# TensorE sums the nine taps of one row in every second chunk of a dynamic convolution

## The chip, the cores and the metric

One core of one Trainium2 chip. The metric is the device time of one execution in microseconds; three runs are shown, and one further execution was profiled. Engines are called TensorE (PE), VectorE (DVE), ScalarE (ACT), GpSimd (POOL) and SyncE (SP); SP, ACT and POOL also issue DMAs.

## What is computed

The reference has two stages over x of shape (4, 64, 64, 128). The second, a graph-attention gate over 524288 edges with a mixture of four experts, is not touched by the change. The first, cut to what matters:

```python
xn = (x - mean_c(x)) / sqrt(var_c(x) + 1e-6)
r = relu(batch_norm(xn @ Wr + br))                   # 128 -> 32
w = (r @ Ws + bs).reshape(B, H, W, 16, 1, 9)          # 9 taps for each of 16 groups
xi = xn @ Wi + bi
patches = stack of the 9 shifted copies of pad(xi), reshaped to (B, H, W, 16, 8, 9)
x = x + sum(w * patches, axis=-1).reshape(B, H, W, 128)
```

The last line is what matters here: for every pixel, 1152 products (128 channels by 9 taps) and 128 sums of nine.

## The kernel before

The order in time is convolution, key sort with the experts beside it, edge passes with gathers by GpSimd, and a last mix of the experts' outputs.

**The convolution** takes two images at a time: partitions hold the 64 columns of both, and a chunk is four image rows (512 pixels). There are 32 chunks, 16 for each pair of images. Each engine has its own program, written out by hand; loops go over pairs of chunks (u = 0 even, u = 1 odd), with the first and last chunks of each half unrolled. All order between engines is by counting semaphores. Step i of the engines works on different chunks:

- VectorE, `conv_step` (L1379): on chunk i. For each row r of four, `products` (L1366) multiplies 1152 values of xi with their weights into a buffer `prod` of two slots (L1370), and `reduction` (L1375) sums each nine taps into `inv` (L1376). Between them stand small parts of the two layer norms: the reciprocal for chunk i-1's second norm (`inverse(1, i-1)`, L1360), which waits for ScalarE's root, directly after the products of row 0; its shift (L1363); the statistics of chunk i+3. At the end L1413 adds `inv` to `xb` (x itself), and statistics of the sum follow; `conv_done` tells it. The step begins with a wait for the first row of chunk i+2's xi part that it needs (`xi_ready`) and for its weights.
- ScalarE, `chunk_copies` (L1126), in this order: second root of chunk i-1 (L1093, waits for `conv_done`), weight copies of i+1 (L1087), first norm of i+2 (L1108), second norm of i-1 (L1117), xnT copy of i+2 (L1064), first root of i+3 (L1058), token copy of i-1 (L1101), then of chunk i+2 the rT copy (L1070), the xiT copy (L1073) and four xi copies (L1079), and the node copy of i-1 (L1123).
- TensorE, `chunk_products` (L964): transposes of chunk i+2 (L918), token transposes of i-1 (L952), then `conv_products(i+2)` (L921): the rT product (L926), the xi product (L928), four weight products (L935, wait for the rT copy), twelve transposes of xiT (L944, wait for the xiT copy), and last `node_products(i-1)` (L955) into bank 7.
- SyncE (L560) loads x and stores the sum and the transposed tokens; the x2 stores wait for `conv_done`. After step 27 it loads the edge list.

PSUM has eight banks of 512 f32: 0 for transposes and the xi product, 1 for the rT product, 2 and 3 for the weights, 4 and 5 for xi, 6 for the tokens, 7 for the node products.

Of the kernel before, what the change touches and what calls it, by code (L numbers as in the profile page):

```python
# [25 lines left out]
F32 = mybir.dt.float32  # L26
# [3 lines left out]
ALU = mybir.AluOpType  # L30
ACT = mybir.ActivationFunctionType
AX = mybir.AxisListType

P = 128
NB, NY, NX, C = 4, 64, 64, 128
# [19 lines left out]
KK, GROUPS = 9, 16  # L55
TAPS = KK * C
# [4 lines left out]
NODE = ROW + HEADS  # L61
# [13 lines left out]
ROWS = 4  # L75
CHUNKS = NY // ROWS
# [22 lines left out]
def some(n):  # L99

    return not isinstance(n, int) or n > 0


def metaformer_block(nc, x, Wr, br, gamma, beta, mean, var, Ws, bs, Wi, bi,
# [3 lines left out]
    with ctx:  # L108
        def sb(name, shape, dt=F32, where=ctx):
            return where.enter_context(nc.sbuf_tensor("sb_" + name, shape, dt))  # L110
# [4 lines left out]
        def sem(name):  # L115
            return ctx.enter_context(nc.semaphore(name))
# [23 lines left out]
        ident = sb("ident", [P, P])  # L140
# [78 lines left out]
        bank = [ctx.enter_context(nc.psum_tensor(f"bank{i}", [P, 512], F32)) for i in range(8)]  # L219


        early = ExitStack()
        xi = sb("xi", [P, (NY + 2) * 3 * C], F32, early)
        xa = sb("xa", [P, 2, ROWS, C], F32, early)
        xb = sb("xb", [P, 2, ROWS, C], F32, early)
# [2 lines left out]
        xiT = sb("xiT", [C, ROWS, P + 4], F32, early)  # L228
        rT = sb("rT", [CR + 1, 2, TOK], F32, early)
        wv = sb("wv", [P, 2, ROWS, KK * GROUPS], F32, early)  # L230
        prod2 = sb("prod", [P, 2 * TAPS], F32, early)
        prod = prod2[:, :]
        inv = sb("inv", [P, ROWS, C], F32, early)
        tn = sb("tn", [P, ROWS, C], F32, early)
        tnT = sb("tnT", [C, 2, TOK], F32, early)
# [83 lines left out]
        def sems(names):  # L319
            return [sem(n) for n in names.split()]  # L320
# [15 lines left out]
        win_placed, win_in = (sems(f"{n}0 {n}1") for n in ("win_placed", "win_in"))  # L336
        (stats1, root1, scaled1, normed1, turned1, xnT_ready, r_psum, rT_ready, xi_psum, xi_ready,
         w_psum, w_ready, conv_done, root2, scaled2, normed2, turned2, tnT_ready,
         node_psum, node_ready, mapped, mapped_ready) = sems(
            "stats1 root1 scaled1 normed1 turned1 xnT_ready r_psum rT_ready xi_psum xi_ready "  # L340
            "w_psum w_ready conv_done root2 scaled2 normed2 turned2 tnT_ready "
            "node_psum node_ready mapped mapped_ready")
        xa_in, xb_in, x2_out, tnT_out = (sems(f"{n}0 {n}1") for n in
                                         ("xa_in", "xb_in", "x2_out", "tnT_out"))
        (node_stored, node_back, last_in, ends_ready, total_in, ends_turned, sinks_turned, counted,
# [123 lines left out]
        def more(i, n):  # L469

            return not isinstance(i, int) or i + n < PAIRS * CHUNKS
# [52 lines left out]
                step(q, c // 2, c % 2)  # L524

        halfway, all_chunks = CHUNKS // 2, CHUNKS
        zero_stores = COLS[0] * (HEADS + ST) // (ZERO_PARTS * 1024)

        def by_expert(b):
# [380 lines left out]
        def _(pe):  # L910
            pe.wait_ge(consts_made, CONSTS)

            def turn_conv(i, u):
                pe.wait_ge(normed1, i + 1)
                if some(i):
                    pe.wait_ge(xnT_ready, i)
                for r in range(ROWS):
                    last = pe.transpose(bank[0][:, r * P:(r + 1) * P], xn[:, u, r], ident[:, :])  # L918
                last.then_inc(turned1, 1)

            def conv_products(i, u):  # L921

                pe.wait_ge(xnT_ready, i + 1)
                if some(i):
                    pe.wait_ge(rT_ready, i)
                pe.matmul(bank[1][0:CR, :], wr[:, :], xnT[:, u, :, 2:P + 2],  # L926
                          start=TR, stop=TR).then_inc(r_psum, 1)
                pe.matmul(bank[0][:, :], wi[:, :], xnT[:, u, :, 2:P + 2], start=TR, stop=TR).then_inc(mapped, 1)  # L928

                pe.wait_ge(rT_ready, i + 1)  # L930
                if some(i):
                    pe.wait_ge(w_ready, i)
                for r in range(ROWS):
                    po = bank[2 + r // 2][:, r % 2 * KK * GROUPS:(r % 2 + 1) * KK * GROUPS]
                    last = pe.matmul(po, rT[:, u, r * P:(r + 1) * P], ws[:, :], start=TR, stop=TR)  # L935
                last.then_inc(w_psum, 1)

                pe.wait_ge(mapped_ready, i + 1)
                for r in range(ROWS):
                    po = bank[4 + r % 2]  # L940
                    if some(ROWS * i + r - 1):
                        pe.wait_ge(xi_ready, ROWS * i + r - 1)
                    for j in range(3):
                        last = pe.transpose(po[:, j * C:(j + 1) * C], xiT[:, r, 2 * j:2 * j + P], ident[:, :])  # L944
                    last.then_inc(xi_psum, 1)

            def turn_tokens(i):
                pe.wait_ge(normed2, i + 1)
                if some(i):
                    pe.wait_ge(tnT_ready, i)  # L950
                for r in range(ROWS):
                    last = pe.transpose(bank[6][:, r * P:(r + 1) * P], tn[:, r], ident[:, :])  # L952
                last.then_inc(turned2, 1)

            def node_products(i, u):  # L955
                pe.wait_ge(tnT_ready, i + 1)
                if some(i):
                    pe.wait_ge(node_ready, i)
                for r in range(ROWS):
                    last = pe.matmul(bank[7][:, r * NODE:(r + 1) * NODE], tnT[:, u, r * P:(r + 1) * P],  # L960
                                     wgat[:, :], start=TR, stop=TR)
                last.then_inc(node_psum, 1)

            def chunk_products(q, c2, u):  # L964
                i = CHUNKS * q + 2 * c2 + u
                if more(i, 2):
                    turn_conv(i + 2, u)
                if some(i):
                    turn_tokens(i - 1)
                if more(i, 2):  # L970
                    conv_products(i + 2, u)
                if some(i):
                    node_products(i - 1, 1 - u)

# [53 lines left out]
            for n in range(EXCHANGES * LISTS):  # L1028
                exchange(n)
                if n == EXCHANGES - 1:  # L1030
                    pe.wait_ge(ends_ready, 1)
                    pe.wait_ge(act_placed, parts_before(n + 1))
                    for a in (0, 1):
                        last = pe.transpose(bank[0][:, a * P:(a + 1) * P], ends[:, 0, 1 - a:P + 1 - a], ident[:, :])
# [11 lines left out]
        def _(act):  # L1046
# [74 lines left out]
            def node_copies(i):  # L1121
                act.wait_ge(node_psum, i + 1)
                act.activation(node[:, ds(ROWS * i, ROWS)].rearrange("p r f -> p (r f)"),  # L1123
                               bank[7][:, 0:ROWS * NODE], ACT.Copy).then_inc(node_ready, 1)

            def chunk_copies(q, c2, u):  # L1126
                c, i, turn = 2 * c2 + u, CHUNKS * q + 2 * c2 + u, CHUNKS // 2 * q + c2
# [147 lines left out]
            for q in range(ROUTES):  # L1275
# [9 lines left out]
                with act.Fori(q * per, (q + 1) * per) as g4:  # L1285
                    for b in range(4):
                        act.wait_ge(tokens_in[b], 32 * (g4 + 1))
                        for e in range(SCALED):
                            for r in range(ROWS):
                                y = by_expert(b)[:, r, e]  # L1290
                                last = act.activation(y, y, ACT.Copy,
                                                      scale=gate[:, ds(ROWS * (4 * g4 + b) + r, 1), e])
# [5 lines left out]
        def _(dve):  # L1298
# [64 lines left out]
                dve.scalar_tensor_tensor(out=shift[:, k], in0=mv[:, k, :, 0], scalar=-1.0, in1=rstd[:, k],  # L1363
                                         op0=ALU.mult, op1=ALU.mult).then_inc((scaled1, scaled2)[k], 1)

            def products(c, u, r):  # L1366

                patch = xi[:, ds((ROWS * c + r) * 3 * C, TAPS)]
                to = prod[:, r % 2 * TAPS:(r % 2 + 1) * TAPS]
                return dve.tensor_tensor(to.rearrange("p (g f k) -> p g f k", g=GROUPS, k=KK),  # L1370
                                         patch.rearrange("p (g f k) -> p g f k", g=GROUPS, k=KK),
                                         over(wv[:, u, r].rearrange("p (g k) -> p g k", k=KK), C // GROUPS, 2),
                                         ALU.mult)

            def reduction(r):  # L1375
                dve.tensor_reduce(inv[:, r], prod[:, r % 2 * TAPS:(r % 2 + 1) * TAPS].rearrange("p (o k) -> p o k", k=KK),  # L1376
                                  AX.X, ALU.add)

            def conv_step(q, c2, u):  # L1379


                c, i, turn = 2 * c2 + u, CHUNKS * q + 2 * c2 + u, CHUNKS // 2 * q + c2

                dve.wait_ge(xi_ready, ROWS * (i + 1) + (1 if more(i, 1) else 0))
                dve.wait_ge(w_ready, i + 1)
                products(c, u, 0)
                if some(i):
                    inverse(1, i - 1)
                flush()
                if some(i):  # L1390
                    shifts(1)
                reduction(0)
                products(c, u, 1)
                if more(i, 3):
                    dve.wait_ge(xa_in[1 - u], 32 * (turn + 2 + u))
                    sums(0, xa[:, 1 - u])
                flush()  # L1397
                if more(i, 3):
                    moments(0, stats1)
                reduction(1)  # L1400
                products(c, u, 2)
                flush()  # L1402
                reduction(2)
                products(c, u, 3)
                if more(i, 3):
                    inverse(0, i + 3)
                flush()  # L1407
                reduction(3)
                if more(i, 3):
                    shifts(0)  # L1410
                flush()
                dve.wait_ge(xb_in[u], 32 * (turn + 1))
                dve.tensor_tensor(xb[:, u], xb[:, u], inv[:, :], ALU.add)  # L1413
                flush()
                sums(1, xb[:, u])
                flush()
                moments(1, conv_done)
# [214 lines left out]
            for k in range(3):  # L1632
                last = dve.tensor_copy(b2_parts[:, k], left)
# [666 lines left out]
```

## Time and profile before

| | us |
|---|---|
| runs (3) | 2764.04, 2764.35, 2765.87 |
| median | 2764.35 |
| profiled execution, its own time | 2762.23 |
| its span, first to last instruction | 2760.4 |
| VectorE busy in the span | 2189.7 |
| ScalarE busy | 795.8 |
| TensorE busy | 925.0 |
| GpSimd busy | 1259.9 |
| convolution stage, from VectorE's first product | 35.8 to about 500 |

Times in views of the trace are counted from the span's start. "Idle before" is the time an engine stood still ahead of an instruction, with what ended it. A TensorE product of f32 operands shows as two matmul records, each with its weight load (PEld). The granted clock is TensorE's, as a share of 2.4 GHz; it has two levels here, 0.50 and 1.00. A stretch's mean lies between.

### The profile page before, as it was taken

To read this page: it belongs to the slowest core of one execution; us is meant where nothing else is said; L and a number is where in the kernel's file an instruction comes from. 1 tells how busy PE (TensorE), PEld (TensorE's weight loads), DVE (VectorE), ACT (ScalarE), POOL (GpSimd) and SP (SyncE) were. 2 spreads that over 40 slices of the span, in tenths; PEclk is the share of its full clock that TensorE was granted. 3 is DMA by queue.
4 is the path that set the end of the run, shared out by engine and by line. 5 is a ranking of instruction groups with operands and counts; after the bars stand their busy time and mean duration, and the time that the engine had idled before them with its cause. 6 is when DMAs were issued, how large, how long until landed. Compare 5 with 4: busy or idle time off the path is not lost.

```text
span 2760.4 us, 21366 instructions
## 1 busy us (share of the span) xinstructions
PE 925.0 (34%) x4419; PEld 598.3 (22%) x4419; DVE 2189.7 (79%) x4219; ACT 795.8 (29%) x1656; POOL 1259.9 (46%) x1230
## 2 busy tenths in 40 slices
PE   5666666499421100983445532250000000000000
PEld 2333333266211100652323322230000000000000
DVE  5999999999989989999889999996634313832888
ACT  4556555244111000442423432231100000000444
POOL 0000000000000065777777777777777777736740
PEclk8777777699755555996777766675555555555555
DMA  2222324992000010331322313124212122343676
GB/s 64 72 70 71 84 75 182 332 100 76 35 0 0 9 23 15 87 87 23 59 58 46 63 35 48 28 57 46 37 20 25 21 19 15 47 44 84 198 254 218
DMA packets 257820, 195.03 MB, mean 71 GB/s; under 512 B 101706, under 2 KB 207547, under 8 KB 257341
## 3 DMA queue, kind: packets, MB, share of 16 engines
q1 hardware_dynamic: 189724, 114.20, 18.2%
q0 software_dynamic: 44544, 37.27, 8.2%
q10 hardware_dynamic: 23458, 42.60, 4.9%
q14 instruction: 70, 0.57, 0.1%
q8 instruction: 24, 0.39, 0.1%
HBM read 94.50 MB, written 99.73 MB: 70 GB/s over the span
## 4 chain that ended last, share of the span: by engine, by line
POOL 40%; DVE 25%; issue 15%; DVEq 13%; DMA 3%; PE 2%; ACT 1%; SPq 0%; ACTq 0%; POOLq 0%
POOL sb_rows_g L779 37%; DVE sb_xi L1676 5%; DVE sb_xi L1669 3%; DVE sb_inv L1376 2%; DVEq L1407 2%; DVEq L1685 2%; DVEq L1397 2%; DVE sb_hid_y L1511 2%; DVE sb_stats L1349 2%; DVE sb_y_new L2257 1%; DVE sb_xi L1724 1%; DVE sb_prod L1370 1%; DVEq L1402 1%; DVE sb_xi L1701 1%; DVE sb_y_new L2264 1%
## 5 line engine op out<-in xcount | busy, mean ns | idle before, releaser
L779 POOL DMA_INDIRECT sb_rows_g<-scr_node,sb_srcs x1024 | 1054.5, 1030 | 312.1 <-issue 311.8
L1676 DVE TENSOR_TENSOR sb_xi<-sb_xi 128x128 f32<-128x128 f32 (+4 forms) x744 | 374.0, 568 | 27.0 <-ACT sb_xi L1174 16.2
L1000 PE MATMUL bank<-sb_ident,sb_xi 128*128 128x128 f32 x448 | 93.6, 383 | 523.4 <-DVE sb_xi L1676 283.9
L1021 PE MATMUL bank<-sb_w,sb_hid_y 128*128 128x128 f32 x2048 | 262.6, 281 | 0.0
L1011 PE MATMUL bank<-sb_tnT_in,sb_w 128*128 128x512 f32 x512 | 234.3, 610 | 56.6 <-DVE sb_sinks L1876 32.7
L1021 PEld LDWEIGHTS bank<-sb_w,sb_hid_y 128*128 128x128 f32 x2048 | 238.2, 191 | 29.0 <-issue 29.0
L779 POOL DMA_INDIRECT sb_hid_y<-scr_level,sb_row_at x8 | 7.8, 973 | 504.9 <-DVE sb_row_at L1435 502.8
L1669 DVE TENSOR_TENSOR sb_xi<-sb_xi 128x768 f32<-128x768 f32 (+3 forms) x232 | 219.4, 946 | 14.4 <-issue 0.9
L1197 ACT ACTIVATE sb_hid_y<-bank,sb_b1c 128x512 f32<-128x512 f32 x256 | 164.4, 690 | 226.8 <-PE bank L1011 224.7
L1670 DVE TENSOR_TENSOR sb_xi<-sb_xi 128x768 f32<-128x768 f32 (+3 forms) x232 | 218.3, 941 | 0.0
L775 POOL DMA_DIRECT2D scr_adst_at_starts<-sb_zeros x1 | 1.0, 1012 | 466.2 <-DMA sb_xi<-in_L_ffn_edge_index 466.2
L1000 PEld LDWEIGHTS bank<-sb_ident,sb_xi 128*128 128x128 f32 x448 | 77.2, 200 | 538.2 <-DVE sb_xi L1676 289.8
L1370 DVE TENSOR_TENSOR sb_prod<-sb_xi,sb_wv 128x1152 f32<-128x1152 f32 x128 | 172.7, 1349 | 17.6 <-ACT sb_xi L1079 12.9
L1042 PE MATMUL bank<-sb_ident,sb_sinks 128*128 128x128 f32 x1 | 0.5, 477 | 530.3 <-DVE sb_sinks L2150 530.3
L1376 DVE TENSOR_REDUCE sb_inv<-sb_prod 128x128 f32<-128x1152 f32 x128 | 172.0, 1344 | 5.0
L2020 DVE TENSOR_TENSOR sb_score<-sb_rows_g,sb_df 128x256 f32<-128x256 f32 x16 | 10.9, 682 | 189.3 <-DMA sb_rows_g<-scr_node,sb_srcs 188.5
L1227 ACT ACTIVATE bank<-sb_drop 128x256 f32<-128x256 f32 x16 | 6.2, 387 | 533.0 <-DVE sb_drop L2047 533.0
L779 POOL DMA_INDIRECT sb_agg<-scr_state,sb_posi x128 | 132.0, 1031 | 44.7 <-issue 38.7
L1205 ACT ACTIVATE sb_y_new<-bank 128x512 f32<-128x512 f32 x128 | 76.4, 597 | 243.0 <-PE bank L1021 243.0
L1701 DVE TENSOR_TENSOR sb_xi<-sb_xi 128x512 f32<-128x512 f32 (+1 forms) x212 | 127.6, 643 | 15.7 <-ACT sb_xi L1179 6.5
L1011 PEld LDWEIGHTS bank<-sb_tnT_in,sb_w 128*128 128x128 f32 x512 | 96.7, 196 | 172.9 <-issue 109.3
L1042 PEld LDWEIGHTS bank<-sb_ident,sb_sinks 128*128 128x128 f32 x1 | 0.2, 183 | 530.5 <-DVE sb_sinks L2150 530.5
(339 smaller groups left out, 2179.6 us busy)
## 6 DMA issues: line engine op xcount, KB each, us to landing
scr_expert_out<-sb_y_new ACTq DMA_DIRECT2D x64, 512.0 KB, 3.8
sb_y_in<-scr_expert_out SPq DMA_DIRECT2D x32, 1024.0 KB, 6.9
scr_state<-sb_zeros POOLq DMA_DIRECT2D x6, 3072.0 KB, 41.1
sb_rows_g<-scr_node,sb_srcs POOLq DMA_INDIRECT x1024
scr_state<-sb_state SPq DMA_DIRECT2D x16, 768.0 KB, 6.2
scr_tnT<-sb_tnT SPq DMA_DIRECT2D x34, 256.0 KB, 2.0
sb_tnT_in<-scr_tnT ACTq DMA_DIRECT2D x34, 256.0 KB, 2.7
sb_xa<-in_x SPq DMA_DIRECT2D x64, 128.0 KB, 2.5
```

The costliest lines, as they stand in the source:

```text
L779: pool.indirect_dma_start(to, None, table, bass.IndirectOffsetOnAxis(ap=index, axis=0), **kw).then_inc(s, 16)
L1000: last = pe.transpose(bank[b][:, m * P:(m + 1) * P], src[:, (4 * b + m) * P:(4 * b + m + 1) * P], ident[:, :])
L1011: pe.matmul(bank[n % 4][:, :], w1[:, e, a * P:(a + 1) * P], tnT_in[:, u], start=TR, stop=TR).then_inc(hid_psum, 1)
L1021: last = pe.matmul(po[:, e * C:(e + 1) * C], hid[u][:, 2 * e + a, r * P:(r + 1) * P], w2[:, e, a], start=FA, stop=e == EXPERTS - 1 and a == 1)
L1197: act.activation(hid[v][:, n], bank[n % 4][:, :], ACT.Gelu, bias=b1c[:, n // 2, n % 2:n % 2 + 1]).then_inc(hid_ready, 1)
L1205: act.activation(y_new[:, v, r], y_bank(v, r)[:, :], ACT.Copy).then_inc(y_taken, 1)
L1370: return dve.tensor_tensor(to.rearrange("p (g f k) -> p g f k", g=GROUPS, k=KK), patch.rearrange("p (g f k) -> p g f k", g=GROUPS, k=KK), ...
L1376: dve.tensor_reduce(inv[:, r], prod[:, r % 2 * TAPS:(r % 2 + 1) * TAPS].rearrange("p (o k) -> p o k", k=KK), AX.X, ALU.add)
L1669: dve.tensor_tensor(vb[:, :, 0], va[:, :, 0], va[:, :, 1], ALU.max if down else ALU.min)
L1670: last = dve.tensor_tensor(vb[:, :, 1], va[:, :, 0], va[:, :, 1], ALU.min if down else ALU.max)
L1676: last = dve.tensor_tensor(vb[:, :, d, :, c], va[:, :, d, :, 0], va[:, :, d, :, 1], ALU.min if c == d else ALU.max)
L1701: dve.tensor_tensor(to, slots(x), slots(y), op)
```

## The change

In even chunks (u = 0) the products of row 0 go to a third slot of `prod`. TensorE then adds the nine taps: nine products of the identity with every ninth element of the slot, accumulated in bank 7 (`sum_row`). It stands in `conv_products(i + 2)` between the xi product and the weight products, or alone where there is no chunk i+2. VectorE leaves out the row-0 reduction, adds rows 1 to 3 of `inv` to `xb` in one instruction, and row 0 from bank 7 in another. The node products move from bank 7 to bank 1, which the rT product uses too, with a wait on each side.

```diff
-        prod2 = sb("prod", [P, 2 * TAPS], F32, early)
+        prod2 = sb("prod", [P, 3 * TAPS], F32, early)
...
+        def prod_of(r, on_pe):
+            slot = 2 if r == 0 and on_pe else r % 2
+            return prod[:, slot * TAPS:(slot + 1) * TAPS]
+
+        def summed_rows(q, c2, u):
+            return CHUNKS // 2 * q + c2 + 1 if u == 0 else None
...
+            def sum_row(turn):
+                if turn is None:
+                    return
+                pe.wait_ge(row_weighed, turn)
+                taps = prod_of(0, True).rearrange("p (o k) -> p o k", k=KK)
+                for k in range(KK):
+                    last = pe.matmul(bank[7][:, 0:C], ident[:, :], taps[:, :, k], start=k == 0, stop=k == KK - 1)
+                last.then_inc(row_summed, 1)
+
-            def conv_products(i, u):
+            def conv_products(i, u, turn=None):
                 pe.wait_ge(xnT_ready, i + 1)
                 if some(i):
                     pe.wait_ge(rT_ready, i)
+                if some(i - 3):
+                    pe.wait_ge(node_ready, i - 3)
                 pe.matmul(bank[1][0:CR, :], wr[:, :], xnT[:, u, :, 2:P + 2],
                           start=TR, stop=TR).then_inc(r_psum, 1)
                 pe.matmul(bank[0][:, :], wi[:, :], xnT[:, u, :, 2:P + 2], start=TR, stop=TR).then_inc(mapped, 1)
+                sum_row(turn)
 
                 pe.wait_ge(rT_ready, i + 1)
...
+                if more(i, 3):
+                    pe.wait_ge(rT_ready, i + 4)
                 for r in range(ROWS):
-                    last = pe.matmul(bank[7][:, r * NODE:(r + 1) * NODE], tnT[:, u, r * P:(r + 1) * P],
+                    last = pe.matmul(bank[1][:, r * NODE:(r + 1) * NODE], tnT[:, u, r * P:(r + 1) * P],
...
                 if more(i, 2):
-                    conv_products(i + 2, u)
+                    conv_products(i + 2, u, summed_rows(q, c2, u))
+                else:
+                    sum_row(summed_rows(q, c2, u))
...
-                               bank[7][:, 0:ROWS * NODE], ACT.Copy).then_inc(node_ready, 1)
+                               bank[1][:, 0:ROWS * NODE], ACT.Copy).then_inc(node_ready, 1)
...
-                products(c, u, 0)
+                on_pe = summed_rows(q, c2, u) is not None
+                last = products(c, u, 0, on_pe)
+                if on_pe:
+                    last.then_inc(row_weighed, 1)
...
-                reduction(0)
+                if not on_pe:
+                    reduction(0)
                 products(c, u, 1)
...
-                dve.tensor_tensor(xb[:, u], xb[:, u], inv[:, :], ALU.add)
+                if on_pe:
+                    dve.tensor_tensor(xb[:, u, 1:], xb[:, u, 1:], inv[:, 1:], ALU.add)
+                    dve.wait_ge(row_summed, summed_rows(q, c2, u))
+                    dve.tensor_tensor(xb[:, u, 0], xb[:, u, 0], bank[7][:, 0:C], ALU.add)
+                else:
+                    dve.tensor_tensor(xb[:, u], xb[:, u], inv[:, :], ALU.add)
```

## Rows read from the trace of the kernel before

**Rows 1.** The page, part 1: busy time, share of the span and instructions.

```profile
PE 925.0 (34%) x4419; PEld 598.3 (22%) x4419; DVE 2189.7 (79%) x4219; ACT 795.8 (29%) x1656; POOL 1259.9 (46%) x1230
```

**Rows 2.** Busy time of the engines in three stretches.

```profile
core 0: us, PE busy (x) PEld busy (x) DVE busy (x) ACT busy (x) POOL busy (x), PEclk, DMA share, GB/s
...
200.00:300.00 100.00, 63.50 (x280) 36.83 (x280) 95.23 (x201) 59.59 (x145) 0.00 (x0) 0.74 0.23 73
...
53.60:67.00 13.40, 11.67 (x36) 7.29 (x36) 11.84 (x27) 6.34 (x16) 0.00 (x0) 0.50 0.25 80
...
336.90:342.20 5.30, 4.13 (x29) 3.23 (x28) 4.86 (x7) 2.68 (x6) 0.00 (x0) 1.00 0.36 107
```

**Rows 3.** Timeline of VectorE (start us, us): first products of chunks 4 and 28.

```profile
94.94 1.36 DVE L1370 TENSOR_TENSOR sb_prod<-sb_xi,sb_wv 128x1152 f32<-128x1152 f32 x1 [0.48 <-issue]
...
446.51 1.36 DVE L1370 TENSOR_TENSOR sb_prod<-sb_xi,sb_wv 128x1152 f32<-128x1152 f32 x1
```

**Rows 4.** Waits from 94 to 447 us: total, times, longest.

```profile
ACT sb_sd L1093 <- DVE sb_mv L1353: 41.3, 25, 2.6
```

**Rows 5.** Timeline of VectorE in steps 20 and 21.

```profile
330.62 1.35 DVE L1376 TENSOR_REDUCE sb_inv<-sb_prod 128x128 f32<-128x1152 f32 x1
331.89 1.35 DVE L1370 TENSOR_TENSOR sb_prod<-sb_xi,sb_wv 128x1152 f32<-128x1152 f32 x1
...
344.96 0.17 DVE L1360 RECIPROCAL sb_rstd<-sb_sd 128x4 f32<-128x4 f32 x1
```

**Rows 6.** VectorE's groups by shape: count, busy us, mean ns, idle before.

```profile
L1413 DVE TENSOR_TENSOR sb_xb<-sb_xb,sb_inv 128x512 f32<-128x512 f32 x24 | 16.6, 692 | 4.0 <-issue 2.7
...
L1676 DVE TENSOR_TENSOR sb_xi<-sb_xi 128x384 f32<-128x384 f32 x40 | 19.6, 553 | 0.7
...
L1676 DVE TENSOR_TENSOR sb_xi<-sb_xi 128x128 f32<-128x128 f32 x132 | 29.9, 295 | 5.1 <-ACT sb_xi L1174 3.8
...
L1993 DVE TENSOR_TENSOR sb_new<-sb_hot,bank 128x1024 f32<-128x1024 f32 x64 | 78.2, 1221 | 4.8
...
L1676 DVE TENSOR_TENSOR sb_xi<-sb_xi 128x1024 f32<-128x1024 f32 x60 | 72.7, 1276 | 1.1
```

**Rows 7.** Timeline of ScalarE: step 20 from 328.63, and the root of step 22.

```profile
328.63 0.30 ACT L1093 ACTIVATE sb_sd<-sb_mv,sb_eps 128x4 f32<-128x4 f32 x1 [1.02 <-DVE sb_mv L1353]
...
335.71 0.77 ACT L1070 ACTIVATE sb_rT<-bank,sb_bn 32x512 f32<-32x512 f32 x1 [0.42 <-PE bank L926]
...
341.69 0.25 ACT L1123 ACTIVATE sb_node<-bank 128x96 f32 x1 [0.31 <-PE bank L960]
...
358.12 0.30 ACT L1093 ACTIVATE sb_sd<-sb_mv,sb_eps 128x4 f32<-128x4 f32 x1 [1.81 <-DVE sb_mv L1353]
```

**Rows 8.** Timeline of TensorE: xi products of steps 8 and 20, weight products of 20.

```profile
160.25 2.08 PE L928 MATMUL bank<-sb_xnT,sb_wi 128*128 128x512 f32 x2
...
335.60 1.71 PE L928 MATMUL bank<-sb_xnT,sb_wi 128*128 128x512 f32 x2
337.24 1.24 PE L935 MATMUL bank<-sb_ws,sb_rT 33*128 33x144 f32 x8
```

**Rows 9.** Timeline at the start of step 2.

```profile
66.18 0.25 ACT L1123 ACTIVATE sb_node<-bank 128x96 f32<-128x96 f32 x1 [1.04 <-PE bank L960]
66.36 0.30 ACT L1093 ACTIVATE sb_sd<-sb_mv,sb_eps 128x4 f32<-128x4 f32 x1
...
66.79 0.18 DVE L1360 RECIPROCAL sb_rstd<-sb_sd 128x4 f32<-128x4 f32 x1 [0.92 <-ACT sb_sd L1093]
```

**Rows 10.** Timeline of TensorE in the expert stage.

```profile
560.15 7.03 PE L1011 MATMUL bank<-sb_tnT_in,sb_w 128*128 128x512 f32 x16
...
568.36 2.05 PE L1021 MATMUL bank<-sb_w,sb_hid_y 128*128 128x128 f32 x16
```

**Rows 11.** VectorE's groups by shape in the edge passes: operand steps of 80, 4 and 16 bytes.

```profile
L2020 DVE TENSOR_TENSOR sb_score<-sb_rows_g,sb_df 128x256 f32<-128x256 f32 x16 | 10.9, 682 | 189.3 <-DMA sb_rows_g<-scr_node,sb_srcs 188.5
...
L2015 DVE TENSOR_TENSOR sb_df<-sb_df,sb_afar 128x256 f32<-128x256 f32 x16 | 6.8, 426 | 1.2
...
L2008 DVE COPY sb_dch_h<-sb_dch 128x256 f32<-128x256 f32 x16 | 6.6, 413 | 1.7 <-issue 0.8
```

More of the change, by code:

```diff
@@ L338, in metaformer_block @@
          w_psum, w_ready, conv_done, root2, scaled2, normed2, turned2, tnT_ready,
-         node_psum, node_ready, mapped, mapped_ready) = sems(
+         node_psum, node_ready, mapped, mapped_ready, row_weighed,
+         row_summed) = sems(
             "stats1 root1 scaled1 normed1 turned1 xnT_ready r_psum rT_ready xi_psum xi_ready "
             "w_psum w_ready conv_done root2 scaled2 normed2 turned2 tnT_ready "
-            "node_psum node_ready mapped mapped_ready")
+            "node_psum node_ready mapped mapped_ready row_weighed row_summed")
         xa_in, xb_in, x2_out, tnT_out = (sems(f"{n}0 {n}1") for n in
@@ L1364, in shifts, with products @@
                                          op0=ALU.mult, op1=ALU.mult).then_inc((scaled1, scaled2)[k], 1)
-            def products(c, u, r):
+            def products(c, u, r, on_pe=False):
                 patch = xi[:, ds((ROWS * c + r) * 3 * C, TAPS)]
-                to = prod[:, r % 2 * TAPS:(r % 2 + 1) * TAPS]
+                to = prod_of(r, on_pe)
                 return dve.tensor_tensor(to.rearrange("p (g f k) -> p g f k", g=GROUPS, k=KK),
```

## The prediction

> **What bounds the kernel now.** I read the page first: VectorE is busy for 2189.7 us of the span, 79% [rows 1]. Then the stretches: in the steady part of the convolution, 200 to 300 us, VectorE works 95.2 us in 100 and TensorE 63.5, at a mean granted clock of 0.74 [rows 2]. So the convolution stage (36 to 500 us) is VectorE's, and what comes behind it (the key sort) begins on VectorE too, so I take a shift of this stage to reach the end one for one. Chunk 4 starts at 94.94 us and chunk 28 at 446.51 [rows 3]: 24 chunks in 351.57 us, 14.65 us each, **29.30 us for a pair** of an even and an odd one. Third, the waits of that stretch: ScalarE waits 41.3 us in 25 times for VectorE's moments before its second root [rows 4], 1.65 us a chunk. This is the number to look at: ScalarE runs its list in order, with TensorE inside it, and the list takes about 14.65 - 1.65 = **13.0 us of each 14.65**. VectorE is the bound, but a second chain lies 1.65 us behind it.
>
> **What is removed and added on VectorE.** In 16 of 32 chunks the row-0 reduction goes: from its start at 330.62 to the next product at 331.89 is 1.27 us [rows 5]. The sum over 128x512 (692 ns) becomes one over 128x384 and one over 128x128; such sums in the sort take 553 and 295 ns, 156 ns more together [rows 6]. The small one reads PSUM; a 128x1024 product with a PSUM operand took 1221 ns and one of the same size without 1276 [rows 6], so I charge nothing for PSUM; the waits are semaphores set long before. Saved: 1.27 - 0.16 = 1.11 us an even chunk, **17.8 us in all if nothing else moves**.
>
> **What costs nothing, and its cover.** The taps are ready: TensorE's token transposes of the same step wait for a shift that VectorE computes after the row-0 products, and the sum stands behind them. The two waits that come with the node products' move to bank 1 ask for things that TensorE has already waited for in the same pass, because ScalarE's list is in order (node copy of chunk i-2 before the xnT copy of chunk i+2; the rT copy of chunk i+2 before its weight products). No DMA is added or moved in its queue; SyncE's x2 stores follow VectorE as before. Without these covers each wait would cost at most the 0.25 us node copy or the 0.77 us rT copy [rows 7].
>
> **What is added on TensorE, and where it stands.** Nine f32 identity products of 128 columns. Other f32 products of this kernel leave two matmul records each, so 18 records. They stand between the xi product (L928) and the weight products (L935) of the chunk two ahead. In step 20 the xi product begins at 335.60 and takes 1.71 us, the weight products follow at 337.24 at once [rows 8]. ScalarE's xi copies, node copy and next root all lie behind. So their length S lengthens the ScalarE/TensorE list of an even step in full: nothing waits there that could hide it.
>
> What an S does: the list of an odd step cannot start before that of the even one is through, and VectorE needs its first result (the root) for the reciprocal behind the row-0 product. The trace has this case once. TensorE ran at 0.50 from 53.6 to 67 us [rows 2]; the node copy came only at 66.18, the root at 66.36, and the reciprocal at 66.79, after 0.92 us of idling for ScalarE [rows 9]. From it I take: root 0.18 us after the node copy's start (0.07 before its end), reciprocal 0.43 after the root's start. From the odd step's reciprocal at 344.96 [rows 5] to the next even root at 358.12 [rows 7] VectorE needs 13.16 us, unchanged. The loop is then 13.0 + S - 0.07 + 0.43 + 13.16 = **26.5 + S for a pair**, against 29.30 before and 28.2 (29.30 - 1.11) if VectorE alone bounds. So the gain is whole up to S = 1.7, gone at **S = 2.8**, and from there each us of S costs 1 us a pair. Step 20 itself: list 328.63 to 341.94 [rows 7], 13.3 us, break-even 2.5. There are 15 such pairs (steps 0 to 28; step 30 has the sum but no products behind it and gains 1 us).
>
> **How long is S?** The nearest row by shape: 16 records of 128x128 f32 products in 2.05 us, 128 ns each, in the expert stage [rows 10]. That is the low end, 18 x 0.128 = 2.3 us, at the high level of the clock (1.00, 2.4 GHz), which in step 20 holds from 336.9 to 342.2 [rows 2]. But there the moving operand lies element after element; here it is every ninth f32, 36 bytes apart. No TensorE row has such a step. VectorE rows have: 128x256 with one operand at a step of 80 bytes (L2020) 682 ns, a like product without it (L2015) 426 ns, a copy at a step of 16 bytes (L2008) 413 ns [rows 11]. So a step of 16 bytes is free and one of 80 doubles the time per element, by 1.0 ns to about 2.0. TensorE at the high level takes 16 records of 512 columns in 7.03 us [rows 10], 0.86 ns a column; an element each 2.0 ns would make a record 128 x 2.0 = 0.26 us, S = 4.7, the high end. I take the doubling, as the row with a like operand has it: 128 x 0.86 = 110 ns more, 238 ns a record, **S = 4.3 us**. At the low level (0.50) records of 128 columns would cost about twice 128 ns anyway, which is the same 4.6.
>
> The Trainium skill ("SBUF — State Buffer", Specifications) says that SBUF is read in 16-byte lines, needs two or more hits in a line for full bandwidth, and that every change of line is penalised. By that rule the 36-byte step is slow on TensorE too, and the change loses; VectorE's 682 against 426 ns agrees [rows 11]; without it S is 2.3 and the change is near zero. The terms above stand on the rows alone.
>
> **The sum.** 15 x (4.3 - 2.8) = 22.5 us lost, 1 us won in step 30: +21.5 us. The profiled execution took 2762.2 us, 2.1 below the median of 2764.35; put on the median it is **2786 us**.
>
> **Rivals.**
> - *Plain pace* (S about 2.4: low end, and now and then the first records before the clock has risen). For it: f32 products take their columns slowly already, 0.86 ns each [rows 10], which may leave room for a slow read. Against: 0.86 is still less than the 1.0 to 2.0 ns that a VectorE element costs [rows 11]. 15 x (2.4 - 2.8) - 1 = -7; but steps with a short list can't gain more than 1.11 and those with a long one lose, so -5: 2759 us. VectorE waits at the reciprocal for much of what it saved.
> - *TensorE stays warm*, the one on the other side (not slower). Place: the stretch from the even step's last node product to the next transposes, where the clock falls today. If the added matmuls keep the high level over it, the rT and xi products of the next lists run at the high level: the xi product, 2.08 us in a low case [rows 8], goes at 16 records in 7.03 us when warm [rows 10], so 0.9 for its two, and the rT product saves as much; with half of that, 1.2 us off each list, the break-even S rises from 2.8 to about 4.0, and it decides where S stays under 2.9, for then the whole 17.8 us come out: 2746 to 2750 us. Against it: the first steps had short gaps too and ran at 0.50 for 13.4 us with TensorE busy 11.67 of them [rows 2].
> - *Far slower reads*: if each record reads the taps twice, S is near 9 and the loop 35.5: +93 us. Nothing in the rows speaks for it but that the price isn't shown.
> That the sum isn't made, or is made in chunks where it isn't read, is excluded by the code: its turns are counted on both sides.
>
> **How the numbers follow.** Doubled read 0.48 (2786, its own range 2769 to 2796 for S of 3.2 to 4.8), plain pace 0.28 (2759), warm clock 0.16 (2748), far slower 0.08 (over 2800). The range reaches from within the warm case to a little over S = 4.8: 2752 to 2800, leaving out most of the far case and half of the warm one. A measurement of this kernel can tell about 0.2%, 5.5 us, from no change. Faster by more: the warm case and 0.12 of the plain one, 0.28. Within: the rest of the plain one and the low edge of the doubled one, 0.20. Slower: 0.52.
>
> **What would show it.** In the profile after: the 18 new records of an even step should take 4.3 us (2.3 if plain); the reciprocal (L1360) should show idle time put down to ScalarE's root in odd steps, about 1.2 us each, and the row-0 product idle time for the xi copies (L1079); ScalarE's 41.3 us before the root should be gone in front of odd steps. The pair should be near 30.8 us. The forecast is wrong if new records come at 128 ns, if the granted clock of the stage rises far above 0.74, or if reciprocal and product don't wait.

## The result, and the profile after

The changed kernel takes **2784.52 us** (median of 3 runs, 2783.79 to 2785.44), against 2764.35 before: 1.0072 times the time, interval 1.0049 to 1.0095. It is slower, by 20 us. The profiled execution took 2785.44 us with a span of 2783.6, 23.2 more than before.

Part 1 of the page after: VectorE lost 15.5 us of work and TensorE gained 66.9 [rows 1].

```profile
PE 991.9 (36%) x4707; PEld 657.7 (24%) x4707; DVE 2174.2 (78%) x4219; ACT 796.8 (29%) x1656; POOL 1260.8 (45%) x1230
```

The timeline after: first the row-0 products that open chunks 4 and 28, with their rows between them left out, and in the middle one pair, the even step from 342.54 us and the odd one from 359.84 (L1120 is ScalarE's second root, L928 the transposes, L948 the rT product, L950 the xi product, L938 the new sum, L958 the weight products, L1397 the products of a row, L1387 the reciprocal, L1150 the node copy).

```profile
start us, us, engine line op out<-in xcount [idle before <-releaser]
97.53 1.36 DVE L1397 TENSOR_TENSOR sb_prod<-sb_xi,sb_wv 128x1152 f32<-128x1152 f32 x1 [0.48 <-issue]
...
342.54 0.30 ACT L1120 ACTIVATE sb_sd<-sb_mv,sb_eps 128x4 f32<-128x4 f32 x1 [0.36 <-DVE sb_mv L1380]
...
345.09 1.11 PE L928 MATMUL bank<-sb_ident,sb_xn 128*128 128x128 f32 x4 [3.31 <-ACT sb_xn L1135]
...
347.67 1.92 PE L948 MATMUL bank<-sb_xnT,sb_wr 128*32 128x512 f32 x2
...
349.51 1.65 PE L950 MATMUL bank<-sb_xnT,sb_wi 128*128 128x512 f32 x2
...
351.00 4.31 PE L938 MATMUL bank<-sb_prod,sb_ident 128*128 128x128 f32 x18
...
354.15 0.56 DVE L1445 TENSOR_TENSOR sb_xb<-sb_xb,sb_inv 128x384 f32<-128x384 f32 x1 [0.18 <-issue]
355.24 1.03 PEld L958 LDWEIGHTS bank<-sb_ws,sb_rT 33*128 33x128 f32 x8 [0.36 <-issue]
...
355.35 0.29 DVE L1447 TENSOR_TENSOR sb_xb<-sb_xb,bank 128x128 f32<-128x128 f32 x1 [0.64 <-PE bank L938]
...
357.94 1.36 DVE L1397 TENSOR_TENSOR sb_prod<-sb_xi,sb_wv 128x1152 f32<-128x1152 f32 x1 [0.91 <-ACT sb_xi L1106]
...
359.69 0.25 ACT L1150 ACTIVATE sb_node<-bank 128x96 f32 x1 [0.31 <-PE bank L985]
359.84 0.29 ACT L1120 ACTIVATE sb_sd<-sb_mv,sb_eps 128x4 f32<-128x4 f32 x1
...
360.16 0.18 DVE L1387 RECIPROCAL sb_rstd<-sb_sd 128x4 f32<-128x4 f32 x1 [0.86 <-ACT sb_sd L1120]
...
373.33 0.30 ACT L1120 ACTIVATE sb_sd<-sb_mv,sb_eps 128x4 f32<-128x4 f32 x1 [0.39 <-DVE sb_mv L1380]
...
465.49 1.36 DVE L1397 TENSOR_TENSOR sb_prod<-sb_xi,sb_wv 128x1152 f32<-128x1152 f32 x1
```

What is to be seen: chunks 4 to 28 take 465.49 - 97.53 = 367.96 us, **30.66 us a pair** against 29.30 [rows 3]. That is 16.4 of the 23.2 us of span; 2.6 are lost before chunk 4 (97.53 against 94.94 [rows 3]) and the last 4.2 behind chunk 28. The 18 new records take 4.31 us and stand on TensorE directly in front of the weight products. ScalarE's list of the even step runs from the root at 342.54 to the end of the node copy at 359.94, 17.4 us; the next root follows at 359.84, and VectorE's reciprocal, which needs it, has idled 0.86 us. From there VectorE needs 373.33 - 360.16 = 13.17 us to the next even root.

The waits after, from 94 to 447 us (engine, what waited, for whom: us in total, times, longest):

```profile
DVE sb_rstd L1387 <- ACT sb_sd L1120: 9.6, 11, 0.9
DVE sb_xb L1447 <- PE bank L938: 9.0, 11, 1.5
DVE sb_prod L1397 <- ACT sb_xi L1106: 8.4, 11, 0.9
...
ACT sb_sd L1120 <- DVE sb_mv L1380: 5.5, 12, 0.7
```

ScalarE's wait before the root, 41.3 us in 25 times before [rows 4], has shrunk to 5.5 us in 12. In its place VectorE waits three times in each pair: for the sum itself, for the xi copies and for the root. VectorE lost work and gained waits. In the even step the bound has passed to the list of ScalarE and TensorE, the chain of their work from one second root to the node copy; in the odd step it is still VectorE, with its 13.17 us.

The windows after show TensorE's granted clock over the same pair:

```profile
core 0: us, PE busy (x) PEld busy (x) DVE busy (x) ACT busy (x) POOL busy (x), PEclk, DMA share, GB/s
...
343.80:350.60 6.80, 5.09 (x12) 2.19 (x13) 6.58 (x15) 4.84 (x12) 0.00 (x0) 0.50 0.23 77
350.60:360.80 10.20, 8.43 (x48) 6.91 (x46) 7.32 (x19) 3.54 (x10) 0.00 (x0) 1.00 0.26 77
360.80:367.60 6.80, 4.87 (x11) 2.11 (x12) 6.65 (x13) 5.13 (x12) 0.00 (x0) 0.50 0.10 39
```

It is at 0.50 (1.2 GHz) from the pause ahead of each step's transposes on, so the rT product and most of the xi product run at the low level, and it is at 1.00 (2.4 GHz) for the sum and what follows. This becomes important below.

### The profile page after: what moved, and what is told of

Its sections match the earlier page's. It is cut to its first block, busy times and chain, and to the rows that moved or that the text cites. A ratio compares the mean times of both kernels' runs of the same rounds, so it can differ in the third digit from the quotient of the medians.

```text
span 2783.6 us, 21954 instructions
## 1 busy us (share of the span) xinstructions
PE 991.9 (36%) x4707; PEld 657.7 (24%) x4707; DVE 2174.2 (78%) x4219; ACT 796.8 (29%) x1656; POOL 1260.8 (45%) x1230
## 4 chain that ended last, share of the span: by engine, by line
POOL 39%; DVE 22%; issue 15%; DVEq 10%; PE 7%; ACT 3%; DMA 3%; ACTq 0%; POOLq 0%; SPq 0%
POOL sb_rows_g L789 36%; DVE sb_xi L1712 4%; DVE sb_xi L1705 3%; PE bank L938 2%; DVEq L1721 2%; DVE sb_hid_y L1547 2%; DVE sb_inv L1403 2%; DVE sb_y_new L2293 1%; DVEq L1438 1%; DVE sb_xi L1760 1%; PE bank L948 1%; DVEq L1428 1%; DVE sb_xi L1737 1%; DVE sb_y_new L2300 1%; DVE sb_stats L1376 1%
## 5 line engine op out<-in xcount | busy, mean ns | idle before, releaser
L1397 DVE TENSOR_TENSOR sb_prod<-sb_xi,sb_wv 128x1152 f32<-128x1152 f32 x128 | 172.9, 1351 | 28.6 <-ACT sb_xi L1106 24.3
L1403 DVE TENSOR_REDUCE sb_inv<-sb_prod 128x128 f32<-128x1152 f32 x112 | 150.5, 1344 | 4.9
```

## The experiments

The theory: the list of ScalarE and TensorE grows by the length S of the sum, S is 4.3 us because of the 36-byte step, and a pair takes the even list plus VectorE's 13.2 us behind it. Ten kernels; for each, the lists are measured in its trace from the start of ScalarE's second root to the end of the node copy, as the mean of the 11 even and the 11 odd steps of chunks 6 to 27, and the pair is the mean from chunk 4 to chunk 28. The time is a median, but lists and pair come from the one profiled execution; that took 2776.45 us in e1 and 2786.41 in e3, 7.4 below and 7.7 above their medians, so these two pairs fit the times beside them to about 0.5 us only (7.4 us over 16 pairs). Each ratio is to the kernel before, run on the same chip.

| kernel | S us | even list | odd list | pair | time us | ratio, interval |
|---|---|---|---|---|---|---|
| before | none | 13.1 | 12.9 | 29.30 | 2764.35 | |
| after | 4.31 | 17.3 | 13.1 | 30.66 | 2784.52 | 1.0072 [1.0049, 1.0095] |
| e1 contiguous | 2.17 | 14.9 | 15.4 | 30.41 | 2783.85 | 1.0064 [1.0050, 1.0078] |
| e2 one tap | 0.62 | 13.3 | 13.0 | 28.12 | 2749.49 | 0.9939 [0.9925, 0.9952] |
| e3 five taps | 2.47 | 15.9 | 14.3 | 30.46 | 2778.72 | 1.0045 [1.0032, 1.0059] |
| e4 both | 4.31 | 17.4 | 13.1 | 30.71 | 2791.72 | 1.0093 [1.0077, 1.0108] |
| e8 tap-major | 2.17 | 15.1 | 15.1 | 30.53 | 2781.96 | 1.0052 [1.0037, 1.0068] |
| e9 contiguous, filler | 2.2 to 2.8 | 15.4 | 11.9 | 28.75 | 2759.99 | 0.9976 [0.9966, 0.9987] |
| e10 filler | 4.31 | 17.3 | 11.9 | 30.64 | 2787.28 | 1.0075 [1.0060, 1.0090] |
| e5 early | 4.50 | 13.5 | 14.0 | 28.62 | 2753.73 | 0.9965 [0.9954, 0.9976] |
| e7 half | 2.3 to 3.9 | 15.0 | 16.9 | 31.62 | 2803.22 | 1.0138 [1.0119, 1.0157] |
| e6 half, early | 2.4 to 4.1 | 14.2 | 14.3 | 28.48 | 2754.92 | 0.9951 [0.9937, 0.9964] |

**e1, contiguous.** TensorE reads neighbouring elements, nothing else differs; the products that it adds up are then not those of one channel.

```diff
-                taps = prod_of(0, True).rearrange("p (o k) -> p o k", k=KK)
+                taps = prod_of(0, True).rearrange("p (k o) -> p o k", k=KK)
```

> The nine products read 128 neighbouring f32 each in place of every ninth (so they add up other products of the slot than the nine taps); all else as in the changed kernel. Theory A (the step of 36 bytes sets the 231 ns of a record, and the length of the sum in ScalarE's and TensorE's list sets the time): a record takes about 128 ns, the sum S = 2.3 us, a pair 26.5 + 2.3 = 28.8 us, and the time is 4 to 8 us under the kernel before, 2756 to 2761 us. Rival B (the 231 ns are the weight load of the identity or the clock): records stay at 231 ns and the time at 2784 us.

The records came 112 ns apart where the changed kernel's come at 231, both at the granted clock 1.00: there the step of 36 bytes is what makes them slow. At 0.50 it matters little: the last sum of e1, at 493.18 us, runs at 0.50 and takes 4.05 us for its 18 records, 213 ns each with neighbouring elements, and records with the step come at 231 there too (e5, below). The Trainium skill ("SBUF — State Buffer", Specifications (TRN2)) says that each crossing into a new 16-byte line of SBUF is penalised; the traces agree at 1.00, with 231 against 112 ns. But the time did not fall: 2783.85 us. A theory that priced S alone has failed here. The timeline of e1 shows an even and an odd step:

```profile
155.88 0.30 ACT L1120 ACTIVATE sb_sd<-sb_mv,sb_eps 128x4 f32<-128x4 f32 x1
...
163.89 2.17 PE L938 MATMUL bank<-sb_prod,sb_ident 128*128 128x128 f32 x18
...
170.27 0.25 ACT L1150 ACTIVATE sb_node<-bank 128x96 f32 x1 [0.31 <-PE bank L985]
...
170.42 0.29 ACT L1120 ACTIVATE sb_sd<-sb_mv,sb_eps 128x4 f32<-128x4 f32 x1
...
177.31 2.08 PE L950 MATMUL bank<-sb_xnT,sb_wi 128*128 128x512 f32 x2
...
179.32 2.29 PE L958 MATMUL bank<-sb_ws,sb_rT 33*128 33x144 f32 x8
...
184.45 1.74 PE L985 MATMUL bank<-sb_wgat,sb_tnT 128*128 128x24 f32 x8
...
186.33 0.25 ACT L1150 ACTIVATE sb_node<-bank 128x96 f32 x1 [1.04 <-PE bank L985]
...
187.07 0.18 DVE L1387 RECIPROCAL sb_rstd<-sb_sd 128x4 f32<-128x4 f32 x1 [1.42 <-ACT sb_sd L1120]
```

and its windows, the clock over the same time:

```profile
163.00:173.20 10.20, 7.09 (x51) 5.93 (x52) 8.76 (x20) 6.09 (x16) 0.00 (x0) 1.00 0.32 99
173.20:193.70 20.50, 16.28 (x51) 9.07 (x48) 17.98 (x40) 11.43 (x28) 0.00 (x0) 0.50 0.17 52
```

The even list shrank to 170.52 - 155.88 = 14.6 us, but the odd one takes 186.58 - 170.42 = 16.2: the granted clock stays at 0.50 for 20.5 us, over all of the odd list but its first 2.8 us and on into the next even one, with TensorE busy 16.28 of them. Weight products take 2.29 us, not 1.24 [rows 8], node products 1.74, against 0.97 in the changed kernel. What the sum gave back in one step the clock took in the next, and now both lists follow each other as the loop.

**e2, one tap**, and **e3, five taps** of the nine; the other taps of row 0 are left out of the sum. The edit is e2's; e3 has range(5) and stops at the fifth.

```diff
-                for k in range(KK):
-                    last = pe.matmul(bank[7][:, 0:C], ident[:, :], taps[:, :, k], start=k == 0, stop=k == KK - 1)
+                for k in range(1):
+                    last = pe.matmul(bank[7][:, 0:C], ident[:, :], taps[:, :, k], start=TR, stop=TR)
```

> TensorE multiplies tap 0 alone, one product in place of nine (the other eight taps of these rows are left out). Theory A: S = 0.5 us is under the 1.7 us that the list has to spare, VectorE alone bounds, the whole 17.8 us come out: 2745 to 2750 us, 28.2 us a pair. Rival C (what costs is the moved node products and their waits, or VectorE's read of PSUM): these are all still there, so the time stays above 2764 us.

> TensorE adds taps 0 to 4 with the 36-byte step (the other four are left out): 10 records in place of 18. Theory A: S = 10 x 0.231 = 2.3 us, as long as 18 records without the step, and so the same time as with neighbouring elements: 2756 to 2761 us. If the number of records counts, and not their length, it is between one tap and the changed kernel in another place than the contiguous one.

e2 has all moves, waits, the PSUM read and the split sum, and gains what was forecast for a kernel that VectorE bounds: 28.12 us a pair (29.30 - 1.11 = 28.2); its time, 2749.49 us, is at the upper end of the 2745 to 2750 expected. So those parts cost nothing, and the saving is real. e3 missed: S is 2.47 us, under the break-even of 2.8, and the pair is still 30.46. Its odd lists are 13 to 14 us in some steps and 16 in others, as in e1, and its even lists 15 to 17, where 13.1 + 2.5 = 15.6 would be due.

**e4, both.** VectorE sums row 0 as before; TensorE's sum is made and not used.

```diff
-                if not on_pe:
-                    reduction(0)
+                reduction(0, on_pe)
...
-                    dve.tensor_tensor(xb[:, u, 1:], xb[:, u, 1:], inv[:, 1:], ALU.add)
                     dve.wait_ge(row_summed, summed_rows(q, c2, u))
-                    dve.tensor_tensor(xb[:, u, 0], xb[:, u, 0], bank[7][:, 0:C], ALU.add)
+                    dve.tensor_tensor(xb[:, u], xb[:, u], inv[:, :], ALU.add)
```

> TensorE makes the sum as in the changed kernel, and VectorE waits for it, but makes the row-0 reduction and the one sum of all four rows itself as before (the sum in bank 7 is not used). VectorE so has 17.8 us more to do than in the changed kernel. Theory A: the loop is 26.5 + 4.3 us for a pair whatever VectorE does in an even chunk, so the time stays within 4 us of the changed kernel, 2781 to 2788 us. Rival D (VectorE is still the bound, and the loss lies in what it waits for itself): 2784 + 18 = 2802 us.

The pair takes 30.71 us, as after (30.66), though VectorE works 1.1 us more in it: in the steady part VectorE's saving is worth nothing. The time itself, 2791.72 us, missed the 2781 to 2788 expected by 3.7 us and is 10 under the rival's 2802. Of the 6.4 us that e4's span is longer than the changed kernel's (2790.0 against 2783.6), 12 pairs at 0.05 make 0.6; the rest lies outside chunks 4 to 28.

**e8, tap-major.** The contiguous read with the right products: VectorE writes row 0 tap by tap, at a step of 512 bytes.

```diff
-                return dve.tensor_tensor(to.rearrange("p (g f k) -> p g f k", g=GROUPS, k=KK),
+                return dve.tensor_tensor(to.rearrange("p (k g f) -> p g f k" if on_pe and r == 0 else "p (g f k) -> p g f k", g=GROUPS, k=KK),
```

> The nine taps with neighbouring reads and the right sum: VectorE writes the products of row 0 tap by tap into the third slot, each write 512 bytes from the last. If VectorE's writes with such a step cost twice, as its reads with a step of 80 bytes do, the product takes 2.4 to 2.7 us in place of 1.35 and the gain on VectorE is gone: 30.4 us or more a pair, 2780 us or more. If they cost nothing, the result is that of the contiguous kernel, 2776 to 2787 us. It gives the price of the write; no theory has it under 2764 us.

S is 2.17 us, the even row-0 product grows from 1.36 to 2.13 us, and the time is 2781.96: as in e1, both lists are about 15 us. The product lies between the two prices expected (1.35 and 2.4 to 2.7 us), and the time fits both of their ranges, so the price of the write is read from the trace and not from the time.

**e9 and e10, filler.** Is it the clock? Eight products that nobody reads, behind the node products, lift it: e9 is e1 with them, e10 the changed kernel with them.

```diff
+                    for _ in range(8):
+                        pe.matmul(bank[6][:, 0:C], ident[:, :], wi[:, :], start=TR, stop=TR)
```

> The kernel with nine neighbouring reads (other products than the nine taps are added up), and behind each step's node products eight more f32 products of the identity with the 128 columns of wi, whose result in bank 6 nobody reads. They fill part of TensorE's pause before the next transposes. Theory E (with the short sum the time was lost to TensorE's clock: the odd steps ran at the level 0.50 for 20.5 us on end, and their list took 16 us in place of 13): if the filler keeps the level up, the odd list comes back to 13 us or less, a pair takes 28.2 to 28.8 us and the time is 2746 to 2760 us. Rival F (the odd list is long for another reason than the level): it stays at 2775 us or more, whatever the level.

> The changed kernel with the same eight products behind each step's node products. Theory E: records with the 36-byte step stay at 231 ns at either level, S = 4.3 us; but if the level stays up, the rT and xi products go at its pace and each list is 1.4 to 1.8 us shorter: the pair falls from 30.7 to about 29 us, the time to 2760 to 2768 us. Rival G (the level does not follow from the pause, or the filler comes in the way of the next transposes): 2784 us or more.

e9: with more work on TensorE the time falls by 24 us to 2759.99; the odd list goes from 15.4 to 11.9 us, the mean granted clock from 200 to 300 us is 0.89 where e1 has 0.67. So in e1 the clock was the cause. For e10 the expectation missed: the mean clock is up there too (0.88, against 0.79 in the changed kernel), the odd list falls to 11.9, and the pair stays at 30.64. The timeline of e10 shows why, with an even step from 345.19 us and an odd one from 361.99 (L1122 the root, L1389 the reciprocal, L1152 the node copy):

```profile
345.19 0.30 ACT L1122 ACTIVATE sb_sd<-sb_mv,sb_eps 128x4 f32<-128x4 f32 x1 [2.16 <-DVE sb_mv L1382]
...
350.32 1.92 PE L948 MATMUL bank<-sb_xnT,sb_wr 128*32 128x512 f32 x2
...
361.84 0.25 ACT L1152 ACTIVATE sb_node<-bank 128x96 f32 x1 [0.31 <-PE bank L985]
361.99 0.29 ACT L1122 ACTIVATE sb_sd<-sb_mv,sb_eps 128x4 f32<-128x4 f32 x1
...
362.31 0.18 DVE L1389 RECIPROCAL sb_rstd<-sb_sd 128x4 f32<-128x4 f32 x1 [0.86 <-ACT sb_sd L1122]
...
366.58 1.05 PE L948 MATMUL bank<-sb_xnT,sb_wr 128*32 128x512 f32 x2
...
367.56 1.13 PE L950 MATMUL bank<-sb_xnT,sb_wi 128*128 128x512 f32 x2
...
373.06 0.25 ACT L1152 ACTIVATE sb_node<-bank 128x96 f32 x1 [0.31 <-PE bank L985]
...
375.48 0.30 ACT L1122 ACTIVATE sb_sd<-sb_mv,sb_eps 128x4 f32<-128x4 f32 x1 [2.17 <-DVE sb_mv L1382]
```

The odd list ends 2.2 us early, and ScalarE waits that time for VectorE, which needs its 13.17 us from reciprocal to the next even root (362.31 to 375.48). With S at 4.3 the odd list is not in the loop, so shortening it gains nothing. The even list, 17.3 us, did not get shorter, because the filler hardly raised the clock there: the clock is at 0.50 from 348.8 to 352.3 us, in this even step, and the rT product still takes 1.92 us in it (1.05 in the odd one), and 1.73 us or more in ten of the eleven even steps. So e10 does not show what a high clock in the even list is worth.

**e5, early, and e7 and e6, half.** e5 is the changed kernel with the sum at the start of the step, ahead of the transposes, where TensorE pauses.

```diff
             def chunk_products(q, c2, u):
+                sum_row(summed_rows(q, c2, u))
...
-                    conv_products(i + 2, u, summed_rows(q, c2, u))
-                else:
-                    sum_row(summed_rows(q, c2, u))
+                    conv_products(i + 2, u)
```

e7 keeps the place and sums in every chunk the nine taps of 64 channels only, VectorE the other 64; e6 is both edits together.

```diff
+HALF = C // 2
...
-            return CHUNKS // 2 * q + c2 + 1 if u == 0 else None
+            return CHUNKS * q + 2 * c2 + u + 1
...
-                    last = pe.matmul(bank[7][:, 0:C], ident[:, :], taps[:, :, k], start=k == 0, stop=k == KK - 1)
+                    last = pe.matmul(bank[7][:, 0:HALF], ident[:, :], taps[:, 0:HALF, k], start=k == 0, stop=k == KK - 1)
```

> The sum of the changed kernel (whole row 0, even chunks, step of 36 bytes, 18 records), but placed at the start of the step's TensorE list, ahead of the step's transposes, where TensorE pauses, in place of between the xi product and the weight products. By the list theory the records still take 4.3 us; they can start when the row-0 product is done, about 1.4 us after it began, and the transposes, which began 2.2 us after the row-0 product in the changed kernel, are held until the sum is through, 5.8 us after it: 3.6 us of the 4.3 stay on the list, the pair comes to about 30.0 us, and the time to 2770 to 2780 us. Rival: the place is what matters, as the sum keeps TensorE's granted clock up for the rT and xi products behind it; these then take 1.05 and 1.13 us in place of 1.92 and 1.65, the list is 1.4 us shorter again, pair about 28.6 us, time 2750 to 2760 us.

> The sums of the half row in every chunk (64 channels on TensorE, the other 64 reduced by VectorE), but placed as in the changed kernel, between the xi product and the weight products. By the list theory the place decides: 2.3 to 2.5 us of records stand on the list of every step, 13.0 becomes 15.4 us and more, a pair 30.8 us or longer, time 2780 to 2800 us (up to 2830 if records are as slow as in the early place, 4.1 us). Rival: half the columns in each step is what helps, since VectorE's own share then fits; then it is as fast as the half row in the early place, pair 28.5 us, time 2750 to 2758 us.

> In every chunk, even and odd, TensorE adds the nine taps of half of row 0 (64 of 128 channels), and the sum stands ahead of the step's transposes, where TensorE has its pause; VectorE reduces the other half itself. Theory A by the rows of the changed kernel: a record of 64 columns takes 0.12 us, S = 2.1 us, from VectorE's first product (1.4 us into the step) to 3.5 us, so the transposes come 1 us later and the list takes 14 us, still under VectorE's 14.65 - 0.49 = 14.16 us; 0.49 us are saved in each of 32 chunks: 2748 to 2754 us. If the list has less to spare than that, or the clock falls for longer as with the short sums: 2764 us or more.

The place decides. With the same 18 records, e5 takes 2753.73 us, 0.35% less than before. Its timeline (L1119 the root, L1149 the node copy):

```profile
349.04 0.30 ACT L1119 ACTIVATE sb_sd<-sb_mv,sb_eps 128x4 f32<-128x4 f32 x1 [0.56 <-DVE sb_mv L1379]
...
350.84 4.50 PE L938 MATMUL bank<-sb_prod,sb_ident 128*128 128x128 f32 x18 [2.75 <-DVE sb_prod L1396]
...
355.16 0.62 PE L928 MATMUL bank<-sb_ident,sb_xn 128*128 128x128 f32 x4
...
356.47 1.05 PE L948 MATMUL bank<-sb_xnT,sb_wr 128*32 128x512 f32 x2 [0.25 <-ACT sb_xnT L1090]
...
357.45 1.13 PE L950 MATMUL bank<-sb_xnT,sb_wi 128*128 128x512 f32 x2
...
362.96 0.25 ACT L1149 ACTIVATE sb_node<-bank 128x96 f32 x1 [0.31 <-PE bank L985]
```

and its windows:

```profile
350.70:354.10 3.40, 3.26 (x14) 3.26 (x15) 3.25 (x13) 2.31 (x6) 0.00 (x0) 0.50 0.21 65
354.10:364.30 10.20, 7.94 (x46) 5.40 (x44) 9.67 (x19) 5.82 (x15) 0.00 (x0) 1.00 0.24 77
```

The transposes come 6.1 us after the root where they came 2.55 us after it in the changed kernel, 3.6 us later, yet the list ends 14.2 us after it (13.5 in the mean, 13.1 before). The clock rises while the sum runs, and behind it the transposes take 0.62 us, not 1.11, the rT product 1.05, not 1.92, the xi product 1.13, not 1.65. The first expectation counted the delay and not this, and missed; its rival held. The sum itself gains nothing from the clock: at 0.50 its records come at 231 ns, as they do at 1.00. Some odd steps run at 0.50 (steps 9, 19 and 25, with lists of 16 to 17 us), and the pair, 28.62, does not reach e2's 28.12.

The waits of e7 from 94 to 447 us:

```profile
DVE sb_rstd L1388 <- ACT sb_sd L1121: 22.9, 22, 2.6
DVE sb_prod L1398 <- ACT sb_xi L1107: 11.4, 11, 2.4
```

Half the columns in the old place: VectorE waits for the root in nearly every step, and the time is 2803.22 us, 3 above the 2780 to 2800 of the list theory and inside the 2830 that it allowed for slow records (the sums took 2.3 to 3.9 us). e6, the same half in the early place, takes 2754.92 us, 0.9 above the 2748 to 2754 expected. Its sums took 2.4 to 4.1 us and not 2.1: at 0.50 its records of 64 columns come every 213 ns, nearly as slowly as the 128 columns of e5 (231 ns), where at 1.00 e7's come every 117 ns. The only wait of VectorE above 2.2 us in total in that stretch is 3.3 us, once, for a load of x. e6 and e5 **beat both kernels**, the one before by 0.49 and 0.35%; their intervals overlap, so the runs do not say which is better.

## Why the prediction was right, and where it was not

- **Direction and size**: 2786 us forecast, 2784.52 measured. That they agree so closely is in part luck: chunks 4 to 28 lost 16.4 us where its sum gives 12 x 1.5 = 18, and the rest of the span lost 6.8 where it gives 3.5. The upper end of its doubled case, 2796 us, is not what its sum gives for S = 4.8, which is 2793.
- **S** was forecast at 4.3 us and took 4.31. The doubling taken over from VectorE's rows [rows 11] fits: 231 ns a record against 238. Its two terms miss in opposite ways, 112 ns without the step where it took 128, and 119 more for it where it took 110; and that TensorE pays at 36 bytes what VectorE pays at 80 was an analogy that came out well. e1, with 112 ns, shows that the step is the cause at 1.00. At 0.50 the pace with the step is the same (e5's row, 14 records in 3.26 us) and without it 213 ns: what the prediction gave for that level, about twice 128 ns whatever the step, held roughly.
- **What costs nothing** held: e2 gains all of VectorE's 1.11 us an even chunk. The split sum costs 0.56 + 0.29 - 0.69 = 0.16 us, as forecast, PSUM read and all (0.69 is L1449 after, the same sum in an odd chunk).
- **The loop** held at this S: even list, root, reciprocal, 13.17 us of VectorE; forecast 30.8, measured 30.66. The reciprocal's idle time is 0.86 us where 1.2 was forecast, since VectorE lost 0.91 already at the row-0 product, as named, and 0.64 at L1447 waiting for the sum itself. That last wait the prediction had put at nothing ("semaphores set long before"). It does not lengthen the loop: the odd root at 359.84 starts behind the node copy without waiting for VectorE. That the odd list stayed at 13.1 us was taken for granted and not worked out; with shorter sums (e1, e8) it did not, so at this S it was luck.
- **What failed is "from there each us of S costs 1 us a pair"**, with its gain below S = 2.8 and the plain-pace rival's 2759 us built on it. It held the lists at 13.0 us whatever is put into them. At S = 2.17 it gives 26.5 + 2.2 = 28.7 us; e1 measured 30.41 and e8 30.53, and e3 30.46 where S = 2.47 gives 29.0. In e1 and e8 the odd list grows to 15 us and more, as TensorE runs most odd steps at 0.50; the two lists, 14.9 and 15.4 us in e1, then fill the pair. In e3 the even list grows as well. With plain reads the change is as slow by the clock as it is by the step: the rival's 2759 us is 25 under e1. e9, where the clock is kept up, comes to 28.75, near the formula.
- **The warm-clock rival** did not come about. The sum does run with the clock at 1.00, but behind the rT and xi products, and in the pause ahead of the next ones the clock is at 0.50 again; S is also over the 2.9 us that the rival asks for. With the sum ahead of these products (e5) much of what the rival promised comes: even list 13.5 us with 4.5 us of sum in it, 2753.73 us against the rival's 2746 to 2750.

Open: why the clock holds 0.50 through most of e1's odd steps and returns within those of the changed kernel, and why e10's filler raises it in the odd steps and hardly in the even ones. No run here separates that, so no rule is given for it.

## What to carry to other kernels

When work moves to an engine with time to spare, look at where in that engine's program order it lands: the same 18 records cost 0.7% between two products that others wait for, and won 0.35% in the pause ahead of them. A break-even read from a trace holds for the clock of that trace; in these runs added or shortened TensorE work came with another clock in the steps behind it, so re-read the list lengths of even and odd steps apart. Before giving TensorE a moving operand, look at its step in bytes: 36 bytes doubled the time of a record here at the high level of the clock, and added 8% at the low one.

## What the runs showed of the hardware

- TensorE records of 128 f32 columns came every 112 ns with neighbouring elements and every 231 ns at a step of 36 bytes (e1, after; granted clock 1.00). At 0.50 they came every 213 and 231 ns (e1's last sum, e5), and records of 64 columns every 213 ns (e6).
- Less TensorE work came with a lower clock, and the saving was lost: 2.1 us less of sum in each even step (e1; 0.67 from 200 to 300 us, against 0.79) came with 2.3 us more on the odd list in the mean. And unused products made a kernel faster (e9 against e1, 24 us).
- VectorE's row product with its output at a step of 512 bytes takes 2.13 us, not 1.36 (e8).
